# The last output product of the second tile, split into two column halves

### Which function is being tuned?

```python
xn = layernorm(x)
s = attention(xn)                 # 16 heads, 4 key heads, window 64; ends in out @ Wo.T
g = silu(ffn(xn))                 # a recurrent net on the last token, a gate, a layer norm
return x + s * g                  # x: (2, 1024, 256), float32
...
out = ctx.reshape(B, H, T, Dh).transpose(0, 2, 1, 3).reshape(B, T, H * Dh)
return out @ Wo.T                 # (T, 2048) times (2048, 256)
```

### Which lines change?

Step 7 leaves the sum of tile two, which now closes after `O:6`. Its product is made in two units `R:0` and `R:1`, each over 128 of the 256 output columns and in a bank of its own. `so:2` and `fin:2` now make x + gate * (steps 4, 5, 6) for the whole tile in another buffer; then for each half k, `rs:k` multiplies the bank of `R:k` by the gate and `rf:k` adds the two. Each half is stored alone, the first by SyncE, the second by ScalarE.

```diff
-    ... bc:0 O:1 C:6 O:3 O:6 O:7
+    ... bc:0 O:1 C:6 O:3 O:6 R:0 R:1
...
-    ... gg:1 so:1 gg:2 so:2 fin:2
+    ... gg:1 so:1 gg:2 so:2 fin:2 rs:0 rf:0 rs:1 rf:1
...
-    vcopy:2 vcopy:1 store:1 store:2
+    vcopy:2 vcopy:1 store:1 half:0
...
-        gsl = gg = so = res = silu_s
+        gsl = gg = res = silu_s
+        so = [silu_s[:, 0], gate_s[:, 1]]
...
+                if kind == "half":
+                    after_dve(sp, "rf", i)
+                    sp.dma_start(out[1][:, half_of(i)], res[:, 1, half_of(i)]).then_inc(st_out[1], 16)
...
+            def project_half(k):
+                j = LAST % KV
+                after_copy(eng, "cTe", LAST)
+                eng.wait_ge(l_wo[j], 16)
+                bank_free(eng, "R", k)
+                for h in range(G):
+                    last = nc.tensor.matmul(bank_of("R", k)[:, 0:128], cT[:, slot(CT_SLOTS, LAST), 128 * h:128 * h + 128],
+                                            Wo[:, G * j + h, half_of(k)], start=(h == 0), stop=(h == G - 1))
+                last.then_inc(pe["R"], 1)
...
+            after_dve(eng, "rf", 1)
+            eng.dma_start(out[1][:, half_of(1)], res[:, 1, half_of(1)]).then_inc(st_out[2], 16)
...
-                    nc.vector.tensor_tensor(so[:, i - 1], projected(i), gg[:, i - 1], ALU.mult).then_inc(dv["so"], 1)
+                    nc.vector.tensor_tensor(so[i - 1], projected(i), gg[:, i - 1], ALU.mult).then_inc(dv["so"], 1)
+                if kind == "rs":
+                    after_pe(eng, "R", i)
+                    after_dve(eng, "gg", TILES)
+                    after_dve(eng, "so", TILES)
+                    nc.vector.tensor_tensor(gg[:, 1, half_of(i)], bank_of("R", i)[:, 0:128], gg[:, 1, half_of(i)],
+                                            ALU.mult).then_inc(dv["rs"], 1)
+                if kind == "rf":
+                    after_wide(eng, "fin", TILES)
+                    after_dve(eng, "rs", i)
+                    nc.vector.tensor_tensor(res[:, 1, half_of(i)], gg[:, 1, half_of(i)], so[1][:, half_of(i)],
+                                            ALU.add).then_inc(dv["rf"], 1)
```

More of the change, by code:

```diff
@@ L29 @@
 STEPS = TILES * KV
+LAST = 7
 DC, HC = D // 128, HID // 128
@@ L52 @@
     d1:1 S:3 S:4 d2:1 T:2 S:5 d2T:1 S:2 mean:3 T:6 S:1 var:3 T:0 S:6 X:3 S:0 d1:2 X:4 C:3 X:2 C:4 X:5 S:7 d2:2 O:4
-    d2T:2 C:5 mean:4 X:6 C:2 var:4 X:0 O:5 C:0 d1:3 X:7 X:1 O:0 C:7 d2:3 C:1 d2T:3 O:2 bc:0 O:1 C:6 O:3 O:6 O:7
+    d2T:2 C:5 mean:4 X:6 C:2 var:4 X:0 O:5 C:0 d1:3 X:7 X:1 O:0 C:7 d2:3 C:1 d2T:3 O:2 bc:0 O:1 C:6 O:3 O:6 R:0 R:1
 """)
@@ L68 @@
     mx:0 pTe:2 cTe:4 pTe:5 msk:7 msk:1 mx:7 rinv:6 mx:1 th:2 rinv:0 norm:0 cen:4 rinv:1 cTe:5 cTe:2 fve:4 pTe:0
-    rinv:7 ft:4 zz:3 pTe:1 th:3 bcv:0 hb:0 gu:1 gu:2 gy:1 gy:2 gst:1 gst:2 gz:1 gz:2 gg:1 so:1 gg:2 so:2 fin:2
+    rinv:7 ft:4 zz:3 pTe:1 th:3 bcv:0 hb:0 gu:1 gu:2 gy:1 gy:2 gst:1 gst:2 gz:1 gz:2 gg:1 so:1 gg:2 so:2 fin:2 rs:0 rf:0 rs:1 rf:1
 """)
@@ L86 @@
     """
-        xT:2 K:2 Q:5 T:6 S:6 C:5
+        xT:2 K:2 Q:5 T:6 S:6 C:5 R:0
     """,
     """
-        Q:0 kT:2 xT:0 T:4 Q:3 T:7 T:5 S:3 T:0 X:3 X:4 X:2
+        Q:0 kT:2 xT:0 T:4 Q:3 T:7 T:5 S:3 T:0 X:3 X:4 X:2 R:1
     """,
@@ L140, in last_of, with half_of @@
     return tile_products(n)[-1]
+def half_of(k):
+    return slice(128 * k, 128 * k + 128)
 def build(nc, x, wq, wk, wv, wo, gw, aggw, d1w, d2w, bcw, cols, rows, wrows, rope, masks, ident, out):
@@ L243, in build @@
         l_vup = sem("l_vup")
-        st_out = [sem(f"st_out{n}") for n in (1, 2)]
+        st_out = [sem(f"st_out{n}") for n in range(3)]
         p_init = sem("p_init")
@@ L349, in copy_waits @@
             if kind == "cTe" and earlier(CT_SLOTS, i) is not None:
-                after_pe(eng, "O", earlier(CT_SLOTS, i))
+                after_pe(eng, *(("R", 1) if earlier(CT_SLOTS, i) == LAST else ("O", earlier(CT_SLOTS, i))))
         block = ctx.enter_context(nc.Block())
@@ L388, in _ @@
                     after_wide(sp, "fin", i)
-                    sp.dma_start(out[i - 1], res[:, i - 1]).then_inc(st_out[i - 1], 16)
-            for n in (1, 2):
-                sp.wait_ge(st_out[n - 1], 16)
+                    sp.dma_start(out[i - 1], res[:, i - 1]).then_inc(st_out[0], 16)
+                if kind == "half":
+                    after_dve(sp, "rf", i)
+                    sp.dma_start(out[1][:, half_of(i)], res[:, 1, half_of(i)]).then_inc(st_out[1], 16)
+            for k in range(3):
+                sp.wait_ge(st_out[k], 16)
         @block.tensor
@@ L630, in _ @@
                     project(i)
+                if kind == "R":
+                    project_half(i)
                 if kind == "mean":
@@ L813, in _ @@
                     after_dve(eng, "so", i)
-                    nc.gpsimd.tensor_tensor(res[:, i - 1], so[:, i - 1], xt[:, i], ALU.add).then_inc(po["fin"], 1)
+                    nc.gpsimd.tensor_tensor(so[i - 1], so[i - 1], xt[:, i], ALU.add).then_inc(po["fin"], 1)
         @block.vector
@@ L995, in _ @@
                     after_dve(eng, "so", i)
-                    nc.vector.tensor_tensor(res[:, i - 1], so[:, i - 1], xt[:, i], ALU.add).then_inc(dv["fin"], 1)
+                    nc.vector.tensor_tensor(so[i - 1], so[i - 1], xt[:, i], ALU.add).then_inc(dv["fin"], 1)
                 if kind == "wplus":
```

### Where does the old version spend its time?

How to read it: one execution, slowest core, us unless ns; L and a number is a source line. 1 busy time by engine, 2 the same in 40 slices (tenths; PEclk the granted TensorE clock), 3 DMA queues, 4 the chain that set the end, 5 groups by cost and what they waited for, 6 DMA issues and landing times.

```text
span 86.8 us, 1641 instructions; the slowest of 8 cores (85.1 to 86.8 us)
## 1 busy us (share of the span) xinstructions
PE 81.0 (93%) x488; PEld 56.1 (65%) x488; DVE 64.0 (74%) x161; ACT 47.1 (54%) x189; POOL 41.2 (47%) x72
## 2 busy tenths in 40 slices
PE   5897899999999999999999999999999999999950
PEld 5772445446453427575678996887996776888830
DVE  1405029999999999999999999999891500577960
ACT  2310177537555998244618999899981565102300
POOL 4142219999994879792634283800475000004230
PEclk9999999999999999999999999999999999999999
DMA  0589999998999999400000000000000000000003
GB/s 25 60 248 388 250 283 312 310 351 319 355 339 256 285 358 309 110 0 0 0 8 0 0 0 0 0 8 4 0 0 0 0 0 0 8 4 0 0 17 104
DMA packets 4059, 10.21 MB, mean 118 GB/s; under 512 B 593, under 2 KB 1682, under 8 KB 3794
## 3 DMA queue, kind: packets, MB, share of 16 engines
q1 hardware_dynamic: 4048, 10.11, 38.4%
q10 hardware_dynamic: 2, 0.00, 0.0%
HBM read 9.45 MB, written 0.26 MB: 112 GB/s over the span
## 4 chain that ended last, share of the span: by engine, by line
PE 73%; DVE 13%; DMA 6%; issue 3%; SPq 1%; ACT 0%; DVEq 0%
PE bank L533 16%; PE bank L397 12%; PE bank L497 8%; PE bank L522 8%; DMA xt<-x 6%; PE bank L505 5%; PE bank L481 5%; PE net L573 5%; PE net L590 5%; PE bank L418 3%; PE bank L407 2%; DVE bank L896 2%; DVE t L887 1%; DVE t L903 1%; DVE sq L929 1%
## 5 line engine op out<-in xcount | busy, mean ns | idle before, releaser
L397 PE MATMUL bank<-Wq,xT 128*128 128x512 f32 x32 | 15.2, 603 | 0.0
L656 ACT ACTIVATE junk<-bank 128x128 bf16<-128x128 f32 (+1 forms) x44 | 11.5, 277 | 6.7 <-PE bank L397 4.5
L533 PE MATMUL bank<-Wo,cT 128*128 128x256 f32 x64 | 14.9, 381 | 0.0
L533 PEld LDWEIGHTS bank<-Wo,cT 128*128 128x128 f32 x64 | 11.8, 190 | 1.9 <-issue 0.4
L781 POOL TENSOR_TENSOR prob<-prob,rinv 128x512 f32<-128x512 f32 x7 | 7.3, 1047 | 10.7 <-DVE rinv L1035 10.4
L676 ACT ACTIVATE prob<-bank,nb 128x128 f32<-128x128 f32 x32 | 11.3, 383 | 0.1
L770 POOL TENSOR_TENSOR t<-t,rq 128x512 f32<-128x512 f32 x8 | 8.3, 1039 | 4.8 <-DVE t L903 4.6
L656 ACT ACTIVATION_READ_ACCUMULATOR junk<-bank 128x1 f32 (+1 forms) x44 | 9.2, 208 | 0.0
L397 PEld LDWEIGHTS bank<-Wq,xT 128*128 128x128 f32 x32 | 5.6, 190 | 5.4 <-issue 5.4
L737 POOL TENSOR_TENSOR rq<-sse,neghalf 128x4 f32<-128x4 f32 x8 | 8.3, 1039 | 0.6
L497 PE MATMUL bank<-kTb,qT 128*128 128x128 f32 x64 | 8.4, 277 | 0.0
(11 more groups left out here) (123 smaller groups left out, 166.9 us busy)
## 6 DMA issues: line engine op xcount, KB each, us to landing
Wq<-wq SPq DMA_DIRECT2D x4, 512.0 KB, 10.6
Wo<-wo SPq DMA_DIRECT2D x4, 512.0 KB, 18.3
d_s<-d1w SPq DMA_DIRECT2D x1, 1024.0 KB, 10.9
d_s<-d2w SPq DMA_DIRECT2D x1, 1024.0 KB, 13.2
Wk<-wk SPq DMA_DIRECT2D x2, 256.0 KB, 5.7
Wv<-wv SPq DMA_DIRECT2D x1, 512.0 KB, 6.9
rows_s<-rows SPq DMA_DIRECT2D x1, 512.0 KB, 17.3
Vb<-Va SPq DMA_DIRECT2D x3, 128.0 KB, 11.5
```

What stands on the lines that cost most here:

```text
L397: last = nc.tensor.matmul(dst, xT[:, n, c, :], w[:, c, :], start=(c == 0), stop=(c == DC - 1))
L533: last = nc.tensor.matmul(projected(n), cT[:, slot(CT_SLOTS, s), 128 * h:128 * h + 128], Wo[:, G * j + h, :], start=(s == first_of(n) and ...
L656: last = nc.scalar.activation(junk[rows_, at % 2, 128 * h:128 * h + 128], bank_of(of, i)[rows_, 128 * h:128 * h + 128], ACT.Square, accum_ ...
```

### How long did it take before?

| What | us |
|---|---|
| median of 3 runs | 89.14 (88.35 to 89.32) |
| the profiled execution | 88.56 |
| its span on the slowest core | 86.8 (other cores 85.1 to 86.5) |
| TensorE busy | 81.0 (93%) |
| VectorE busy | 64.0 (74%) |
| ScalarE busy | 47.1 (54%) |
| GpSimd busy | 41.2 (47%) |
| the output stores, from issue to landing | 1.7 to 1.8 |

### What did the forecast say?

The prediction took VectorE's queue after the gate product as the bound: 0.73 us later, less 0.1 for the smaller last store, net 0.6 us on 89.14. It forecast 89.7 us, range 89.0 to 90.3.

### What happened to the run time?

Run time went up by 0.57%.

| What | Before | After |
|---|---|---|
| median of 20 runs, us | 88.87 (88.04 to 89.32) | 89.34 (88.73 to 91.75) |
| ratio to before | | 1.0057, 95% interval 1.0031 to 1.0084 |
| the profiled execution, us | 88.56 | 89.27 |
| its span, slowest core, us | 86.8 | 87.5 |
| TensorE busy, us | 81.0 | 81.8 |

The kernel is slower by 0.57% of 88.87 us, or 0.51 us: small, but the interval lies above 1. Every ratio in this document leaves out executions over 1.5% above the fastest of the same kernel (1 of 20 here, 2 of 12, 4 of 12 and 2 of 10 in the experiments), while medians and ranges take all. The size is less sure than the sign: 29 more executions of the kernel before, timed together with the experiments, had a median of 89.08 us, 0.21 above that of these 20.

A forecast was written before the change was run, and what follows sets the result against it.

The forecast's parts named there:

- VectorE's queue behind the gate product: Last stretch: six VectorE operations instead of two become the limit, ending at 85.25 us against 84.52, 0.73 later.
- VectorE's sum: From the gate product's end at 83.01 us: 2 x 0.46 + 4 x 0.33, giving 85.25 us.
- The operation over 128 columns: VectorE's half-wide multiply or addition, estimated at 0.29 us from 0.42 for 256 columns and 0.68 for 512.
- the same 0.04 us: Time between dependent VectorE operations in the last stretch, included in 0.46 and 0.33 us per operation.
- The early half: First output half, ready near 82.8 us on TensorE, waits behind VectorE's early work and brings nothing.
- The store: Kernel's end: 2.3 us after the last addition is mostly fixed; the half-sized last store gives 0.1 us back.
- The way to a faster kernel: Rival: ScalarE's half-sized last store lands 0.9 us or more sooner, giving 88.9 us; no separate chance stated.
- The step that missed: TensorE's last product: two halves at 0.99 us each take about 1.98 us instead of 1.78.
- The level: Time of the whole kernel before, taken as 89.14 us, from which 89.7 us was forecast.

### Why was the prediction right on the whole, and where a term was off?

**The main cause.** The prediction said that VectorE's queue behind the gate product would take over from TensorE as the limit. It did. The change puts an early multiplication and addition over 256 columns (the early pair), and then two half-wide pairs, where two operations over 256 columns had been. Before, the last VectorE operation ended 1.51 us after the gate product, 0.63 of them idle; after the change it ended 2.17 us after it, with no idle time. With the early pair left out (steps 4 to 6 missing from tile two's output) and all else of the change kept, it ended 1.30 us after it, and the kernel took 0.994 of the time before (interval 0.9892 to 0.9988) instead of 1.0057 (1.0031 to 1.0084). Averaged over the cores, its span was 0.80 us shorter than with the early pair (interval 0.64 to 0.97). The chain that ended last ran through TensorE's output products before, through the gate's operations on GpSimd and VectorE with the change, and through TensorE again without the early pair.

**VectorE's sum.** Forecast were 2.24 us from the gate product's end to the last addition (2 x 0.46 + 4 x 0.33); measured 2.17. The operation over 128 columns, estimated at 0.29 us from those over 256 and 512, took 0.28 to 0.29. Halving the columns saves only 0.13 of 0.42 us, so each cut of an operation in two costs about 0.16 us of the queue (2 x 0.29 - 0.42); two such cuts behind the early pair cost 0.32 us (VectorE's last operation ended 8.87 instead of 8.55 us after the start of `hb`, the VectorE operation that takes the recurrent net's last result and serves as the mark). The Trainium skill, "VectorE: DVE Perf Modes", section "The TRN2 errata — SBUF-src ops pay a fixed extra latency per instruction", has a fixed cost for each instruction with a source in SBUF, and gives a float32 tensor_tensor add over N elements as (N + 151)/0.96 ns, measured there at 512 and 2,048. Carried to these widths, as an estimate, 128 columns take 0.291 us and 256 take 0.424; the trace agrees, with 0.28 to 0.29 and 0.42, for the multiplications that read PSUM as well.

**Where the sum was lucky.** The forecast put the same 0.04 us ahead of each of the six operations. Measured, the three that have two semaphore waits ahead of them and need the result just written (the early multiplication and both additions of the halves) start 0.10 to 0.11 us after its end, and the early addition, with one wait, 0.04 after it. The two multiplications of the halves, which need nothing of the operation just ahead, start 0.08 us before it ends. These add up to 0.19 us against 0.24 forecast. That long and negative gaps nearly cancel was not foreseen; the queue as the limit was.

**The early half brought nothing.** The prediction said that both halves would wait behind the early pair, and that only the last store ends the kernel. The first half's multiplication started at 84.17 us, when TensorE had already finished both halves at 83.92. There was nothing left to overlap.

**The store.** Allowed were 0.1 us back from the smaller last store; measured 0.12 (2.26 to 2.14 us, means of eight cores). With the last half issued by SyncE, as the whole store was before, the stretch was 2.05 us, so the size helps by 0.21 and ScalarE's issue seems to give 0.09 of it back, from one profiled execution each. The Trainium skill, "DMA: Bandwidth & Descriptors", section "Anatomy of one DMA — SWDGE (gpsimd) path", gives about 2.0 us fixed plus bytes/436e3 us for a DMA issued by GpSimd, most of the fixed part being the wait for the confirmed write. These stores are issued by SyncE and ScalarE, so what follows from it here is an estimate only: 64 KB less would save 0.15 us. The 0.12 and 0.21 seen lie on either side of that, but the landings are shorter than the fit's 2.15 us for 64 KB: 1.6 to 1.7 us, and 1.7 to 1.9 for 128 KB. They show that most of the time doesn't shrink with the size. The way to a faster kernel, a store that lands 0.9 us sooner, did not come.

**The step that missed.** The prediction gave the product in halves 0.20 us of TensorE time more (1.98 instead of 1.78). Measured from first start to last end, the halves took 1.95 us and the whole product 1.89. TensorE ended 7.35 instead of 7.29 us after the start of `hb`: 0.06 later. One half was priced at 0.99 us, the time from the start of eight records with 128 columns to the start of another product behind them. Of that, the seven steps inside the group are 0.78 us (its 1.06 less the last record's 0.28), 0.11 each, and the step to the other product is 0.21. The sixteen records of the two halves follow one another at 0.11 (eleven of them, ten steps and a last record, take 1.39 us), so a longer step was counted with each half that does not occur in it. Since TensorE was no longer the limit, the error cost the sum nothing.

**The level.** The forecast of 89.7 us stood on the median of three runs, 89.14; over 20 runs the kernel before has 88.87. The difference, forecast at 0.6 us, was 0.51 as timed and 0.54 as summed from the traces. Of the 0.36 us from 89.7 to 89.34, 0.27 is therefore the level and 0.09 the size of the effect.

**How the loss divides.** With the early pair but without halves VectorE ended 0.34 us later than before. The ratio of 0.9996 (0.9948 to 1.0043) neither confirms nor excludes that size, but the span averaged over the cores was 0.29 us longer (interval 0.13 to 0.44). The halves cost another 0.32 us behind the early pair and gain 0.21 us without it, so neither part has a price of its own.

**What stays open.** The 0.51 us rests on 20 executions of the kernel before; 29 others had a median 0.21 us higher. The traces sum to 0.54 and the mean over the cores gives 0.65 (0.54 to 0.77), so the loss is real and its size is known only to some 0.2 us.

### What carries over to other kernels?

Idle time of an engine just ahead of the last operation is a budget, not a gift: here 0.63 us, against a queue that the change made 1.29 us longer (2.17 us against the 1.51 - 0.63 that it was busy before). Before cutting a final product so that what follows it can start earlier, add up the whole queue of the engine that does the following work, from its last unavoidable input, with each piece at the time that a piece of its width takes (here 0.29 us for half of a 0.42 us operation). Column halves pay when they only replace what follows the product (0.65 us behind TensorE's end instead of 0.92, for 0.06 us more of TensorE), not together with a partial sum made ahead of them on the same engine.

### What did the runs show of the hardware that was not expected?

A store of 64 KB as the last act ended the span 0.09 us sooner when SyncE issued it than when ScalarE did (2.05 against 2.14 us from the last addition, means of eight cores). The issue of that last store took 0.38 us on ScalarE and 0.33 on SyncE, which would explain 0.05; the rest is not located. With one profiled execution for each, the difference is likely and not more.

Four half-wide operations on VectorE do not start at even steps: 84.17, 84.55, 84.76, 85.15 us. The addition that needs the result just written starts 0.38 us after the start of its multiplication, and the next multiplication, which needs nothing of it, 0.21 us after the addition, while that one is still running.

A second semaphore wait ahead of an operation costs time of its own. With two waits the addition of a half starts 0.10 us after its multiplication ends; with one of them taken away, in the kernel without the early pair, 0.03 to 0.04 us after it. The early multiplication, with two waits, starts 0.10 us after the gate product ends, and the early addition behind it, with one, 0.04. In a queue of short operations, what counts is which neighbour depends on which, and how many waits stand between them.
